# Spreading the empty slots of an expert schedule, and a fourth row buffer, in a macaron MoE layer

### What is the reference?

```python
x = x + 0.5 * ffn(layernorm(x))        # inv 0
x = x + attention(layernorm(x))        # one head of 128, causal
x = x + 0.5 * ffn(layernorm(x))        # inv 1, same weights
# ffn(h), 2048 tokens of 1024, 32 experts of 512, 4 of them for each token:
idx, w = route(h)                      # sigmoid scores, best 2 of 4 groups, best 4 experts
routed = sum_k w[:, k] * (silu(h @ gate[idx_k].T) * (h @ up[idx_k].T)) @ down[idx_k].T
shared = (silu(h @ sg.T) * (h @ su.T)) @ sd.T      # inner width 1024
return routed + shared
```

### What does the change do?

Two things change. With n tiles in use, slot j now stands for tile floor((j * n + 0.5) / 96), computed on VectorE; it holds that tile only if slot j + 1 stands for another one, and is empty otherwise. An empty slot takes the expert of the tile that follows it. And the rows have four buffers in place of three (the fourth in a part of the shared experts' hidden buffer); at step m GpSimd first issues the row gather of step m+5, which waits for the transposes of step m+1, and then waits for the up projection of step m and issues gate/up of step m+4.

```diff
-XB = 3
+XB = 4
-    xg = [xln[:, 0:1024], xln[:, 1024:2048], xg2[:, :]]
+    xg = [xln[:, 0:1024], xln[:, 1024:2048], xg2[:, :], hfm[:, 1024:2048]]
...
+        k = dv(v.tensor_scalar(out=tile_f, in0=iota_j[:, :], scalar1=scan[1][:, 47:48],
+                               scalar2=0.5, op0=ALU.mult, op1=ALU.add))
+        v.wait_ge(dv.sem, k)
+        k = dv(v.tensor_scalar(out=tile_i, in0=tile_f, scalar1=256.0 / NSCHED,
+                               scalar2=None, op0=ALU.mult))
+        v.wait_ge(dv.sem, k)
+        k = dv(v.tensor_scalar(out=tile_i, in0=tile_i, scalar1=8, scalar2=None,
+                               op0=ALU.arith_shift_right))
+        v.wait_ge(dv.sem, k)
+        k = dv(v.tensor_copy(out=tile_t, in_=tile_i))
+        v.wait_ge(dv.sem, k)
+        k = dv(v.tensor_tensor(out=tile_j, in0=tile_t[:, 0:NSCHED],
+                               in1=tile_t[:, 1:NSCHED + 1], op=ALU.is_equal))
+        v.wait_ge(dv.sem, k)
+        k = dv(v.scalar_tensor_tensor(out=tile_j, in0=tile_j, scalar=2.0 * NSCHED,
+                                  in1=tile_t[:, 0:NSCHED], op0=ALU.mult, op1=ALU.add))
+        v.wait_ge(dv.sem, k)
...
-            out=b4[:, :, 0, :], in0=iota_j[:, :].unsqueeze(1).broadcast_to([128, 4, NSCHED]),
+            out=b4[:, :, 0, :], in0=tile_j.unsqueeze(1).broadcast_to([128, 4, NSCHED]),
...
-            in1=iota_j[:, :].unsqueeze(2).broadcast_to([128, NSCHED, 32]), op=ALU.is_le))
+            in1=tile_t[:, 0:NSCHED].unsqueeze(2).broadcast_to([128, NSCHED, 32]), op=ALU.is_le))
...
-        for k in range(XB):
+        for k in range(XB - 1):
             pool_sp_x(g, inv, k, bound)
         for k in range(NL):
             if k == 0:
                 g.wait_ge(S["sh_d"], 64 * inv + 32)
             elif k == 2:
                 g.wait_ge(S["sh_d"], 64 * inv + 64)
+                pool_sp_x(g, inv, XB - 1, bound)
             pool_sp_w(g, k, bound, 0)
             pool_sp_w(g, k, bound, 1)
         pool_sp_x(g, inv, XB, bound)
         for m in range(NSCHED):
             J = NSCHED * inv + m
+            if m + XB + 1 < NSCHED:
+                pool_sp_x(g, inv, m + XB + 1, bound)
             if m + NL < NSCHED:
                 g.wait_ge(S["sp_u"], J + 1)
                 pool_sp_w(g, m + NL, bound, 0)
-                pool_sp_x(g, inv, m + NL, bound)
             if m >= 1:
                 if m - 1 + NL < NSCHED:
                     g.wait_ge(S["sp_d"], 2 * J)
                     pool_sp_w(g, m - 1 + NL, bound, 1)
                 pool_sp_out(g, inv, m - 1, bound)
```

More of the change, by code:

```diff
@@ L40 @@
     "sh_g", "sh_u", "sh_act", "sh_mul", "sh_d", "sh_acc",
-    "sp_x0", "sp_x1", "sp_x2", "sp_tr", "sp_xt",
+    "sp_x0", "sp_x1", "sp_x2", "sp_x3", "sp_tr", "sp_xt",
     "sp_wg0", "sp_wg1", "sp_wg2", "sp_wg3",
@@ L129, in build_program @@
     iota_m = sb("iota_m", [128, 128], BF16)
-    iota_j = sb("iota_j", [128, NSCHED], BF16)
+    iota_j = sb("iota_j", [128, NSCHED + 1], BF16)
     tril4 = sb("tril4", [128, 16], F32)
@@ L187, in build_program @@
     schede = wr[:, 3712:3712 + NSCHED]
+    tile_f = wr[:, 512:513 + NSCHED]
+    tile_i = wr[:, 640:641 + NSCHED].bitcast(I32)
+    tile_j = wT_sb[1][:, 10752:10752 + NSCHED]
+    tile_t = wT_sb[1][:, 10880:10881 + NSCHED]
     oha = [wT_sb[1][:, 8192 + 512 * i:8192 + 512 * (i + 1)] for i in range(2)]
@@ L959, in pool_setup @@
                  allow_small_or_imprecise_dtypes=True))
-        n(g.iota(iota_j[:, :], [[1, NSCHED]], base=0, channel_multiplier=0,
+        n(g.iota(iota_j[:, :], [[1, NSCHED + 1]], base=0, channel_multiplier=0,
                  allow_small_or_imprecise_dtypes=True))
```

### What does the profiler show before the change?

One profiled execution on the slowest core, in us unless ns is written; L12 is line 12 of the kernel. 1 busy time (PEld: TensorE's weight loads), 2 busy tenths in 40 slices (PEclk: granted clock), 3 DMA queues, 4 the chain that ended last, 5 costly groups with the idle time before them and its releaser, 6 DMA issues.

```text
span 2730.7 us, 30487 instructions; the slowest of 8 cores (2638.0 to 2730.7 us)
## 1 busy us (share of the span) xinstructions
PE 1774.7 (65%) x9739; PEld 840.1 (31%) x9739; DVE 923.8 (34%) x1599; ACT 522.7 (19%) x846; POOL 791.6 (29%) x800
## 2 busy tenths in 40 slices
PE   0478955766878767852474589665678687878700
PEld 0233322333433333321222233232334333333300
DVE  1575311111212112228647673211112122212256
ACT  0500111211212212212335001011112122212200
POOL 2001033434544445520000000133445354545300
PEclk9989988888988889975685799888889899999955
DMA  9203269999797997987711004499997986988798
GB/s 206 72 1 53 52 136 183 201 182 176 165 182 168 181 186 150 192 192 268 222 31 62 1 12 93 81 185 186 195 191 156 173 159 145 203 184 186 168 309 305
DMA packets 128360, 422.73 MB, mean 155 GB/s; under 512 B 60864, under 2 KB 60992, under 8 KB 110290
## 3 DMA queue, kind: packets, MB, share of 16 engines
q0 software_dynamic: 102288, 328.51, 60.7%
q1 hardware_dynamic: 25922, 92.28, 9.8%
HBM read 1361.18 MB, written 117.44 MB: 541 GB/s over the span
## 4 chain that ended last, share of the span: by engine, by line
DMA 35%; PE 30%; DVE 14%; issue 9%; POOL 5%; another core or an unknown queue 5%; ACT 1%; DVEq 1%; POOLq 0%; SPq 0%; ACTq 0%
DMA xln<-xln_d,rowi 17%; DMA xg<-xln_d,rowi 11%; PE pa L350 5%; PE pa L341 5%; PE pb L325 5%; DVE x_sb L798 4%; DMA wT<-pout_d 4%; PE pb L287 4%; PE pa L271 3%; PE pa L261 3%; PE pb L302 2%; POOL wT L996 2%; POOL pout_d L1005 1%; DMA x_sb<-x 1%
## 5 line engine op out<-in xcount | busy, mean ns | idle before, releaser
L996 POOL DMA_INDIRECT wT<-wch,idxwi x288 | 287.9, 1000 | 572.5 <-PE pb L287 199.7
L988 POOL DMA_INDIRECT xln<-xln_d,rowi x128 | 129.7, 1013 | 722.5 <-issue 316.9
L341 PE MATMUL pa<-wT,xgT 128*128 128x512 bf16 x1152 | 286.9, 394 | 78.1 <-DVE xgT L763 72.1
L325 PE MATMUL pb<-wT,hfm 128*128 128x512 bf16 x1152 | 314.1, 422 | 8.1 <-DVE hfm L771 4.8
L771 DVE COPY hfm<-pb 128x512 bf16<-128x512 bf16 x192 | 81.5, 425 | 657.5 <-PE pb L311 482.6
L350 PE MATMUL pa<-wT,xgT 128*128 128x512 bf16 x1152 | 273.9, 381 | 0.0
L784 DVE TENSOR_TENSOR sG<-pa,sG 128x512 bf16<-128x512 f32 x192 | 132.7, 691 | 362.3 <-PE pa L350 207.5
L763 DVE COPY xgT<-pb 128x1024 bf16<-128x1024 bf16 x192 | 131.4, 684 | 352.0 <-PE pb L302 339.1
L302 PE MATMUL pb<-ident,xln 128*128 128x128 bf16 x1024 | 87.9, 236 | 241.6 <-DMA xln<-xln_d,rowi 236.3
L902 ACT COPY spool<-pb 128x512 f32<-128x512 f32 x192 | 110.6, 587 | 545.4 <-PE pb L325 533.8
L902 ACT COPY xfm<-pb 128x512 f32<-128x512 f32 x192 | 110.6, 587 | 493.3 <-PE pb L325 466.6
(11 more groups left out here) (181 smaller groups left out, 1937.8 us busy)
## 6 DMA issues: line engine op xcount, KB each, us to landing
wT<-pout_d SPq DMA_DIRECT2D x32, 2048.0 KB, 9.7
wT<-wsh POOLq DMA_DIRECT2D x4, 3072.0 KB, 27.4
x_sb<-x SPq DMA_DIRECT2D x4, 2048.0 KB, 20.8
xln_d<-xln SPq DMA_DIRECT2D x32, 256.0 KB, 2.0
y<-x_sb SPq DMA_DIRECT2D x16, 512.0 KB, 10.6
wT<-wch,idxwi POOLq DMA_INDIRECT x288
xln<-xln_d,rowi POOLq DMA_INDIRECT x128
xfm<-wch,idxwi POOLq DMA_INDIRECT x96
```

The lines of the kernel that those rows point to most:

```text
L325: i_ = te.matmul(pD[h2][:, 0:512], hT[k % 2][:, 128 * c:128 * (c + 1)], wL[b][:, o:o + 512], start=(c == 0), stop=(c == IC - 1))
L341: i_ = te.matmul(pGU[k % 2][:, 0:512], xT[:, 128 * kk:128 * (kk + 1)], wL[b][:, 512 * kk:512 * (kk + 1)], start=(kk == 0), stop=(kk == KC ...
L996: g.indirect_dma_start(out=wL[b][:, WCOL[part][0]:WCOL[part][1]], out_offset=None, in_=wch[part], in_offset=IndirectOffsetOnAxis(idxwi[:, ...
```

### What were the times without the change?

| | us |
|---|---|
| median of 3 runs | 2715.68 (2709.03 to 2742.84) |
| profiled execution, its own time | 2732.28 |
| its span on the profiled (slowest) core | 2730.7 |
| spans of the 8 cores | 2638.0 to 2730.7 |
| TensorE matmul busy | 1774.7 (65%) |
| VectorE busy | 923.8 (34%) |
| GpSimd's queue (q0), share of 16 engines' span | 60.7% |

### Did it help?

The kernel now needs 0.66% more time.

The changed kernel is slightly slower: 2746.74 us, median of 20 runs (2730.85 to 2777.43), beside 2731.33 us for the kernel before (20 runs, 2709.03 to 2789.19). The ratio is 1.0066, 95% interval 1.0042 to 1.009. Some executions on this chip are disturbed on one half of it: medians here are of all runs, ratios and the times of single cores leave out what was disturbed, and where too few runs were left, no ratio is given.

What follows compares the result with a forecast made beforehand. In the sparse stages TensorE and the software DMA queue run nearly level, the queue ending the waits. Net 2.4 us for each of 51 waits made about 120 us; 85 taken gave 2,630 us, range 2,555 to 2,705.

Steps and rivals of the forecast that it cites:

- the spread: Sparse stages' schedule: empty slots leave the fourth lane's last part, moving load from the saturated first third; no separate size.
- what was waited for and where the wait would go: Sparse stages: TensorE's 341 us of row waits, queued behind same-slot gate/up weights, would move to the gate matmul.
- net 2.4 us for each of 51 waits: TensorE's row waits: 5.3 us gained, 2.9 us lost to later weight issue; about 120 us, of which 85 taken.
- The free quarter: Later part of the second sparse stage: DMA engines 0.74 to 0.78 busy, taken as room for the moved load.
- The rival that the prediction named: Gate matmuls: later-issued weights stall them longer than rows did, queue no better filled; about 2,760 us, no separate chance.

Runs made afterwards that it cites:

- the spread alone: Only the change's new assignment of tiles to slots, against the kernel before, keeping three row buffers and the old order of issue: 2732.15 us, ratio 1.005.

### Why was the prediction wrong?

Forecast were 2,630 us (2,555 to 2,705), 3% faster; measured was 0.66% slower, above the range.

**The main cause: the new order of issue delays the weights, and loses about what the fourth row buffer gains.** The change puts the row gather, and with it a wait for the next step's transposes, ahead of the load of gate and up weights. The loads leave GpSimd 4.37 us after the step's gate activation in place of 2.57 us (medians). Exchanging the two statements, so that the weights go first and all else stays as in the change, takes the kernel from 1.0066 to 0.9912 of the time before; adding a delay of 2.0 us back alone, by a later wait and without moving the row ahead, takes it to 1.0029 (GpSimd's later issues of the step move back with it). So the late issue costs 1.2 to 1.5%, some 30 to 40 us, and gives back about all of what the fourth row buffer brings: 1.4%, by the step from the spread alone (1.005) to the spread with four buffers and weights first (0.9912). What is left is about the spread's own 0.5%.

The kernel's time is that of its slowest core, and which core that is changes with the spread. On the mean of the eight cores the buffer gains 36 us, the late issue loses 25 and the spread loses 25. So without the spread the other half of the change is not lost altogether: with the schedule of before, four row buffers and the late issue, the one run that counts took 2700.12 us beside a median of 2722.38, and the medians of its cores were 17 us shorter on average, though that of the slowest only 6.

**Right: what was waited for and where the wait would go.** The prediction took the rows to be late because they stood behind the weights of the same slot, and the wait to move to the gate matmul; with the change 2 us of such waits are left (mean of the 8 cores), and on core 0 387 us of waits for rows became 350 us of waits for weights. It also saw that the weights would leave later. What untied the rows was the step of lead that the fourth buffer gives, not the order: with the weights issued first in each step, the waits for rows are 2 us as well.

**Wrong in size: "net 2.4 us for each of 51 waits".** This was the step that failed first. It set 5.3 us gained, because the wait moves behind a group of transposes and a down projection, against 2.9 us lost by the later issue, and made 120 us of it, of which it took 85. Both came from mean durations of single matmuls multiplied by eight. Matmuls overlap: in the timeline eight transposes take 0.61 us and the down projection ends 2.3 us after the transposes begin. The delay is 1.8 us. The balance is half a microsecond, not 2.4; for 51 waits that is an estimate of 27 us, and with this half of the change alone the cores were 17 us shorter on average. With the spread in place the runs put the balance at about nothing: +1.2 to 1.5% against -1.4%. The Trainium skill, "Trainium Kernel Development and Optimization", section Performance Expectations, says that matmul busy time is a bad measure of how close a kernel is to roofline, because matmuls are pipelined. On the pipelining this trace agrees: eight times the transposes' mean of 236 ns is 1.9 us, three times the 0.61 us that they take. The row that the prediction read had the better number beside the mean: 1,024 of these transposes kept TensorE busy for 87.9 us, which is 0.69 us for eight.

**Wrong in sign: the spread.** In the prediction it was to take load from a full first third and put it where a quarter of the DMA time was free. It did so: the steps of the first third went from 9.6 to 9.0 us. But the other two thirds went from 8.0 and 8.2 to 8.6 and 8.4 us, the stage was no shorter, and the spread alone is 0.5% slower (interval 0.03 to 0.96%), 25 us or 0.9% on the mean of the cores. The free quarter was not spare time of a queue that could take more at no cost, and another run fits that: with rows and results taken out of the second stage altogether the queue was a fifth idle, and TensorE still waited for weights, 98 us in a window of 700. What the spread added is shown in part: new cuts of the lanes load one expert more on each core on average, 3.15 MB or, by estimate, some 16 us of the queue. The rest of its cost, which differs from core to core, stays open.

**The rival that the prediction named**, weights issued later that stall the gate matmuls longer than the rows did, is what happened, at 2,747 us in place of its 2,760. It had no chance of its own: 7% went to anything over 2% slower, and its 2,760 us lies in the 25% for anything within 2%. It should have weighed far more, since the prediction itself had computed the delay and then subtracted it from an inflated gain.

### What carries over to other kernels?

On a queue that is issued in order, put first what is awaited soonest after its buffer comes free, and prefetch the small things behind it: with one weight buffer for a lane, a load that left 1.8 to 2.0 us later at each step cost 1.2 to 1.5%, while a row that was already a step ahead lost nothing by going second. Idle share of DMA engines in a stretch was not room for more work here, where each load has one buffer and few steps to land; look at when a load may be asked for, and at when it is asked for. Take the length of a group of matmuls from the timeline, or from the busy time of its row, not from the mean of one. And where the slowest core sets the time, look at all cores: a part that cost 25 us on their mean showed as 0.5%, because it also relieved the core that had been slowest.

### What was not expected of the hardware?

Each indirect DMA takes GpSimd 1.0 us to issue and 0.3 us to the next, whether or not it moves data: four of them in a step are 5.2 us, and a fast step takes 5.85 us (gate matmuls begin at 485.08 and 490.93 us on core 0 of the changed kernel). So GpSimd is nearly full in a fast step, and the row that is put ahead of the weights delays them by its whole issue and by what it waits for.

With weights alone in the second stage, core 5's queue moved 171 GB/s while busy (95.37 MB in 79.6% of 700 us), counted as they land in 2 bytes for a value; they are stored in 4, so by estimate it read about 342 GB/s. With rows and results among them it moved 195 GB/s. The Trainium skill, "HBM Reference", section Specifications (TRN2), gives a core about 358 GB/s where both cores of a pair stream. The reading rate here is near that; no run had one core of a pair idle, so the cause is not shown.
